# Side jobs in the rings of max and exponential scores, and exponentials of two banks, in a fused attention kernel

## The chip, the cores and the metric

The kernel runs on one NeuronCore of one Trainium2 chip. The metric is device time in microseconds (us), taken as the median of several executions. The core has TensorE (PE; PEld is its weight load), VectorE (DVE), ScalarE (ACT), GpSimd (POOL) and SyncE (SP, which only issues transfers here). TensorE writes into PSUM, which has eight banks of 512 float32 columns over 128 partitions; VectorE and ScalarE read it.

## The reference

The input x has 16 sequences of 512 rows and 128 columns. Three layers follow each other:

```
x = x + 0.5 * moe(layernorm(x))        # 8 experts, top 2, capacity 193
x = x + attention(layernorm(x))        # 16 heads of 8 columns
x = x + 0.5 * moe(layernorm(x))
```

Attention computes, for each sequence and head, scores = q k' / sqrt(8) + slope * (-|i - j|), masked to j <= i, softmax over j, the product with v, and then the output projection with its bias. Everything is float32 outside; inside the kernel q and k are carried as three bfloat16 parts each.

## The kernel before

`macaron` runs `moe_layer`, `attention`, `moe_layer`. The change is in `attention` alone, which is written as one `walk` that every engine follows with its own callbacks. The walk has steps b from -3 to 16, unrolled. In step b the exponentials and values of sequence b are computed, the maxima of sequence b+1, the projections of queries and keys of sequence b+2, and the layer norm of sequence b+3. A step has two halves (hf), one for each half of the head pairs, and a half has 22 places n.

At each place stands, in this order:

- a max unit M(n) of sequence b+1 (`take_max_scores`): TensorE writes scores into one bank, VectorE takes the row maxima with one tensor_reduce (`find_max`, L1119);
- at 18 of the 22 places (`EXP_AT`: n = 0 to 3, 5 to 8, 10 to 13, 15 to 18, 20, 21) an exponential unit E of sequence b (`take_exp_scores`): TensorE writes transposed scores into one bank, from which the maxima have been subtracted, and ScalarE writes their exponentials to SBUF (`exponentiate`, L1017);
- a step of preparation: the splits of q and k on POOL, or the layer norm on VectorE, POOL and ScalarE. The four normalised tiles of ScalarE (L1073) stand at places 8 to 11 of the second half;
- a side job (`SIDE_WORK`). First half: project_q at 2, shift_hi at 4, turn_o1 at 9, project_k at 12, turn_o at 14, output at 17, project_v at 21. Second half: shift_lo at 4, turn_o0 at 9, turn_h at 14. VectorE reads the results of turn_o0, turn_o1 and output, ScalarE those of the other seven. For each, TensorE writes a bank and the reader copies it on;
- a weighing of values (`weigh_values`, `PV_AT`): P(3) of the half before at place 4, P(0) at 9, P(1) at 14, P(2) at 19. After P(3) ScalarE copies the sums out (`copy_values`, L1027).

PSUM holds 3 banks for max units, 3 for exponential units, one for the values (`pv_ps`) and one for all side jobs (`side_ps`). Each step counts its units from 0, and unit m uses bank m modulo 3: a step has 44 max units and 36 exponential units. TensorE's wait before unit m is for the read of the unit that used the bank last. A side job waits on TensorE until the side job before it has been read (`side_read`); its reader waits for `turned`. The order of work on each engine is the order of the walk, so an instruction that waits holds back all behind it on its engine. The order is written out by hand in the dictionaries above; no planner is involved.

Results of shift_hi and shift_lo go by SP's transfers into the q operand (`place_shift`), for exponentials one half later. project_q and project_k are split on POOL (`split`, L820 to L830), stored to DRAM by SP (`store_parts`) and read back (`stack`) for the maxima of the step after.

The lines that the steps below name: L900 and L904 max scores, L926 and L935 exponential scores, L951 values, L963 turn_h, L965 project_q and project_k, L971 project_v, L978 the shifts, L983 turn_o, L986 output, L992 turn_o0 and turn_o1 (all on TensorE); L1039 v, L1045 h, L1050 the copies of q and k, L1060 the shift's, L1063 turn_o's (all on ScalarE); L1161 and L1163 turn_o0 and turn_o1, L1130 and L1136 the layer norm's statistics (on VectorE).

Of the kernel before, what the change touches and what calls it, by code (L numbers as in the profile page):

```python
# [580 lines left out]

MAX_UNITS = 22
# [85 lines left out]
def attention(nc, x, consts, ops):  # L668
# [12 lines left out]
    with ExitStack() as ctx:  # L681
# [58 lines left out]
        turned = sem("turned")  # L740
        side_read = sem("side_read")
        rden_done = sem("rden_done")
        NM, NE, NV = HALVES * MAX_UNITS, HALVES * EXP_UNITS, HALVES * NPV


        order = [what for g in SIDE_WORK for what in g.values()]

        def present(b, what):

            if not isinstance(b, int):  # L750
                return True
# [5 lines left out]
        L = len(order)  # L757
        before = {-3: 0}
        for n in range(-2, NSEQ + 2):
            before[n] = before[n - 1] + sum(present(n - 1, what) for what in order)  # L760

        def use(b, what):

            here = order[:order.index(what) + 1]
            if isinstance(b, int):
                return before[b] + sum(present(b, w) for w in here)
            return b * L + (before[2] - 2 * L + len(here))

# [13 lines left out]
        def there(b):  # L782
            return not isinstance(b, int) or 0 <= b < NSEQ
# [22 lines left out]

        def dve_splits(b, which):
# [3 lines left out]
        def split(eng, ops_of, passed, b, par, half, what):  # L811

            s, n = int(what[-2] == "k"), int(what[-1])
            if n == 0:
                eng.wait_ge(side_read, use(b - 2, "project_k" if s else "project_q"))
# [18 lines left out]
        def _(sp):  # L834
# [8 lines left out]
            def stack(b, par, half, hf):  # L843

                pairs = slice(hf * PAIRS // 2, (hf + 1) * PAIRS // 2)
                if after(b, 1):
                    sp.wait_ge(exp_out, (b - 2) * NE + (hf + 1) * NE // 2)
# [9 lines left out]
            def place_shift(b, par, half, hf):  # L857

                sp.wait_ge(side_read, use(b if hf else b - 1, "shift_hi" if hf else "shift_lo"))
# [21 lines left out]
        def _(pe):  # L881
            def take_max_scores(b, par, half, hf, n):

                i, heads = max_unit(n)
                m = hf * MAX_UNITS + n
# [3 lines left out]
                if m >= RING:  # L889
                    pe.wait_ge(max_read, b * NM + (m - RING + 1))  # L890
                elif after(b, 0):
                    last = max(k for k in range(NM) if k % RING == m % RING)
                    pe.wait_ge(max_read, (b - 1) * NM + (last + 1))
                before_block = i * BLOCK
                width = before_block + BLOCK
                for c, hh in enumerate(heads):
                    r, at = HP * hf + hh, c * width
                    if i > 0:
                        for low in (0, SIDE):
                            nc.tensor.matmul(max_ps[m % RING][low:low + BLOCK, at:at + before_block],  # L900
                                             q_st[par][low:low + FAR_ROW, r, before_block:width],
                                             k_st[par][low:low + FAR_ROW, r, 0:before_block], start=True, stop=True)
                    for low in (0, SIDE):
                        mm = nc.tensor.matmul(max_ps[m % RING][low:low + BLOCK, at + before_block:at + width],  # L904
# [4 lines left out]
            def take_exp_scores(b, par, half, hf, n):  # L909

                m = hf * EXP_UNITS + n
# [3 lines left out]
                if m >= RING:  # L915
                    pe.wait_ge(exp_done, b * NE + (m - RING + 1))
                elif after(b, 0):
                    last = max(k for k in range(NE) if k % RING == m % RING)
                    pe.wait_ge(exp_done, (b - 1) * NE + (last + 1))
                bank = exp_ps[m % RING]  # L920
# [19 lines left out]
            def weigh_values(b, par, hf, k):  # L940

                pe.wait_ge(exp_done, b * NE + (hf * EXP_UNITS + PV_UNITS[k][1]))
                if k == 0:
                    if hf > 0 or after(b, 0):
                        pe.wait_ge(pv_read, b * HALVES + hf)
                    if hf == 0:
                        pe.wait_ge(side_read, use(b - 1, "project_v"))
# [261 lines left out]
```

## Time and profile before

| | |
|---|---|
| median of 3 runs | 915.35 us (914.8 to 916.04) |
| the profiled execution | 917.0 us, of which the span from first to last instruction 915.2 us |
| TensorE busy | 810.6 us (89%), weight loads 459.3 us (50%) |
| VectorE busy | 700.6 us (77%) |
| ScalarE busy | 614.7 us (67%) |
| GpSimd busy | 383.3 us (42%) |
| granted TensorE clock, mean | 0.955 of full |

The first layer runs to about 160 us, attention from there to about 755 us, and the last layer to the end. A matmul is pipelined and its end is modelled, so the moments at which TensorE stands still are best read from the weight loads. In the timeline a row that says x4 joins four instructions that follow each other; the time is that of all four, and the idle time in brackets is what came before the first, with what ended it. "issue" there means that the profile shows no releaser.

### The profile page before, as it was taken

To read this page: it belongs to the slowest core of one execution; us is meant where nothing else is said; L and a number is where in the kernel's file an instruction comes from. 1 tells how busy PE (TensorE), PEld (TensorE's weight loads), DVE (VectorE), ACT (ScalarE), POOL (GpSimd) and SP (SyncE) were. 2 spreads that over 40 slices of the span, in tenths; PEclk is the share of its full clock that TensorE was granted. 3 is DMA by queue.
4 is the path that set the end of the run, shared out by engine and by line. 5 is a ranking of instruction groups with operands and counts; after the bars stand their busy time and mean duration, and the time that the engine had idled before them with its cause. 6 is when DMAs were issued, how large, how long until landed. Compare 5 with 4: busy or idle time off the path is not lost. (4 is left out here: it accounts for less than half of the span.)

```text
span 915.2 us, 30391 instructions
## 1 busy us (share of the span) xinstructions
PE 810.6 (89%) x11106; PEld 459.3 (50%) x11106; DVE 700.6 (77%) x2518; ACT 614.7 (67%) x1506; POOL 383.3 (42%) x582
## 2 busy tenths in 40 slices
PE   4999999268999999999999999999999976999997
PEld 2454554024555555555555555555556544545453
DVE  4999998348778777777777877877878414999996
ACT  3777776113777777777777777777777753777775
POOL 3788888322331231241242142143130002788787
PEclk9999999556999999999999999999999996999999
DMA  6600000232332232232242242132131001010111
GB/s 168 109 0 0 0 0 1 71 115 94 107 117 94 75 123 89 74 128 86 72 136 85 66 140 89 62 135 96 60 130 38 3 1 23 25 34 23 34 29 41
DMA packets 59091, 63.50 MB, mean 69 GB/s; under 512 B 8736, under 2 KB 52640, under 8 KB 58848
## 3 DMA queue, kind: packets, MB, share of 16 engines
q1 hardware_dynamic: 58976, 61.88, 21.2%
q8 instruction: 83, 1.36, 0.7%
q14 instruction: 32, 0.26, 0.1%
HBM read 32.24 MB, written 29.36 MB: 67 GB/s over the span
## 5 line engine op out<-in xcount | busy, mean ns | idle before, releaser
L1119 DVE TENSOR_REDUCE att_neg_max<-att_max 128x1 bf16<-128x512 f32 (+6 forms) x704 | 375.3, 589 | 119.8 <-PE att_max L904 116.7
L1017 ACT ACTIVATE att_probs<-att_exp 128x512 f32<-128x512 f32 x576 | 305.1, 600 | 99.6 <-PE att_exp L935 99.4
L900 PE MATMUL att_max<-att_k_st,att_q_st 51*64 51x448 bf16 (+6 forms) x1792 | 193.1, 287 | 25.0 <-DVE att_neg_max L1119 15.8
L926 PE MATMUL att_exp<-att_q_st,att_k_st 53*64 53x512 bf16 (+7 forms) x2048 | 196.3, 289 | 5.0 <-ACT att_probs L1017 4.4
L365 ACT ACTIVATE moe_scaled<-moe_hi,moe_gates 128x128 f32<-128x128 f32 x512 | 145.5, 369 | 68.1 <-PE moe_hi L312 65.0
L525 DVE SCALAR_TENSOR_TENSOR x<-moe_lo,moe_gates,x 128x128 f32 (+1 forms) x512 | 160.1, 338 | 14.2 <-PE moe_lo L306 13.3
L900 PEld LDWEIGHTS att_max<-att_k_st,att_q_st 51*64 51x64 bf16 x1792 | 93.9, 108 | 133.1 <-DVE att_neg_max L1119 89.2
L951 PE MATMUL att_pv<-att_probs,att_v 128*32 128x512 f32 (+7 forms) x2048 | 151.1, 411 | 0.9 <-ACT att_probs L1017 0.9
L904 PE MATMUL att_max<-att_k_st,att_q_st 64*64 64x64 bf16 x2048 | 148.6, 194 | 0.0
L820 POOL TENSOR_SCALAR att_parts<-att_qk 128x512 bf16<-128x512 f32 x31 | 19.1, 617 | 280.0 <-ACT att_qk L1050 280.0
L306 PE MATMUL moe_lo<-moe_we,moe_hT 128*128 128x512 f32 x256 | 136.2, 614 | 0.0
L312 PE MATMUL moe_hi<-moe_we,moe_hT 128*128 128x512 f32 x256 | 133.2, 602 | 0.0
L935 PE MATMUL att_exp<-bf_consts 64*64 64x128 bf16 (+1 forms) x1152 | 125.0, 212 | 0.0
L402 POOL TENSOR_TENSOR moe_part<-moe_scaled 128x256 f32<-128x256 f32 x128 | 93.9, 734 | 38.0 <-ACT moe_scaled L365 31.0
L904 PEld LDWEIGHTS att_max<-att_k_st,att_q_st 64*64 64x64 bf16 x2048 | 99.6, 110 | 0.0
L926 PEld LDWEIGHTS att_exp<-att_q_st,att_k_st 53*64 53x64 bf16 x2048 | 84.1, 106 | 17.4 <-ACT att_probs L1017 14.2
L951 PEld LDWEIGHTS att_pv<-att_probs,att_v 128*32 128x32 f32 x2048 | 55.3, 109 | 51.7 <-issue 33.1
L312 PEld LDWEIGHTS moe_hi<-moe_we,moe_hT 128*128 128x128 f32 x256 | 49.5, 193 | 62.9 <-issue 59.3
L395 POOL TENSOR_TENSOR moe_rstd<-moe_veps,f_consts 128x4 f32<-128x4 f32 x32 | 32.5, 1016 | 110.9 <-DVE moe_veps L454 108.1
L935 PEld LDWEIGHTS att_exp<-bf_consts 64*64 64x64 bf16 x1152 | 64.1, 106 | 10.2
L343 ACT ACTIVATE moe_hn<-x,moe_nmr,moe_rstd 128x128 f32 (+1 forms) x128 | 52.7, 493 | 16.6 <-DVE moe_nmr L459 16.5
L416 POOL TENSOR_TENSOR x<-x,moe_part 128x128 f32 (+1 forms) x128 | 58.5, 457 | 12.7 <-DVE x L525 12.5
(82 smaller groups left out, 955.9 us busy)
## 6 DMA issues: line engine op xcount, KB each, us to landing
qk_parts<-att_parts SPq DMA_DIRECT2D x32, 384.0 KB, 3.3
att_q_st<-qk_parts SPq DMA_DIRECT2D x64, 192.0 KB
att_k_st<-qk_parts SPq DMA_DIRECT2D x64, 192.0 KB
qk_parts<-att_parts SPq DMA_DIRECT2D x32, 256.0 KB, 2.8
x<-in_L_attn_x SPq DMA_DIRECT2D x16, 256.0 KB, 3.0
qk_parts<-att_parts SPq DMA_DIRECT2D x32, 128.0 KB, 3.4
out<-x SPq DMA_DIRECT2D x16, 256.0 KB, 2.3
moe_we<-in_L_ffn_We SPq DMA_DIRECT2D x2, 512.0 KB, 4.7
```

The costliest lines, as they stand in the source:

```text
L306: nc.tensor.matmul(lo_ps[t][:], hT[par][:, t * P:(t + 1) * P], we[:, 0:HE, :], start=True, stop=True).then_inc(lo_out, 1)
L312: nc.tensor.matmul(hi_ps[t % 2][:], hT[par][:, t * P:(t + 1) * P], we[:, HE:E, :], start=True, stop=True).then_inc(hi_out, 1)
L365: ins = nc.scalar.activation(scaled[t % 2][:, e, :], hi_ps[t % 2][:, e, :], ACT.Copy, scale=gates[par][:, t, HE + e:HE + e + 1])
L402: nc.gpsimd.tensor_tensor(part2[t % 2][:], scaled[t % 2][:, 0:2, :], scaled[t % 2][:, 2:4, :], ALU.add).then_inc(part_step, 1)
L525: nc.vector.scalar_tensor_tensor(out=xt(b, t), in0=lo_ps[t][:, e, :], scalar=gates[par][:, t, e:e + 1], in1=xt(b, t), op0=ALU.mult, op1=AL ...
L900: nc.tensor.matmul(max_ps[m % RING][low:low + BLOCK, at:at + before_block], q_st[par][low:low + FAR_ROW, r, before_block:width], k_st[par] ...
L904: mm = nc.tensor.matmul(max_ps[m % RING][low:low + BLOCK, at + before_block:at + width], q_st[par][low:low + SIDE, r, before_block:width], ...
L926: nc.tensor.matmul(bank[out_at:out_at + BLOCK, c:c + S - j * BLOCK], k_st[par][low:low + FINE_ROW, r, j * BLOCK:(j + 1) * BLOCK], q_st[par ...
L935: mm = nc.tensor.matmul(blocks[:, 0:step_to * len(parts) - step_to + 1:step_to, :], consts.ident_b[low:low + BLOCK, low:low + BLOCK], rows ...
L951: mm = nc.tensor.matmul(pv_ps[VW * hh:VW * (hh + 1), j * BLOCK:S], v[par][:, j, HP * hf + hh, :], probs[:, n, c:c + S - j * BLOCK], start= ...
L1017: nc.scalar.activation(probs[:, n, :], exp_ps[m % RING][:], ACT.Exp).then_inc(exp_done, 1)
L1119: nc.vector.tensor_reduce(neg_max[par][:, hf, heads[0]:heads[0] + len(heads), i], max_ps[m % RING][:, 0:len(heads) * width].rearrange("p ( ...
```

## The change

The bank of the side jobs is given up. turn_o0, turn_o1 and output (`DVE_READS`) take places in the ring of max units, and the other seven side jobs take places in the ring of exponential units, which gets that bank as its fourth. The places of both rings are numbered through the whole kernel (`max_at`, `exp_at`), and use k of a ring has bank k modulo 3 or modulo 4. TensorE waits, before each use, for the read of the use 3 or 4 places earlier. The semaphores `turned` and `side_read` are gone; side jobs count in `max_out` and `max_read` or in `exp_out` and `exp_done`. Where a side job needed another's result, and had it through the order of side jobs, it now waits for it by name. Both rings are one tensor each. Where two exponential units stand in successive places, the first of them even, ScalarE skips the first and does both with one instruction of 1024 columns after the second, and counts two. The bias product at the start goes to `pv_ps`.

```diff
-        RING = 3
-        max_ps = [ps(f"max{i}", [P, S]) for i in range(RING)]
-        exp_ps = [ps(f"exp{i}", [P, S]) for i in range(RING)]
+        MAX_RING, EXP_RING = 3, 4
+        max_ps = ps("max", [P, MAX_RING, S])
+        exp_ps = ps("exp", [P, EXP_RING, S])
         pv_ps = ps("pv", [P, S])
-        side_ps = ps("side", [P, S])
...
+        max_at, exp_at = {}, {}
+        for b in range(-3, NSEQ + 1):
+            walk(b, b % 2, b // 2, lambda c, par, half, hf, n: max_at.update({(c, hf, n): len(max_at)}),
+                 lambda c, par, half, hf, n: exp_at.update({(c, hf, n): len(exp_at)}), None,
+                 lambda c, par, half, what: (max_at if what in DVE_READS else exp_at).update(
+                     {(c, what): len(max_at if what in DVE_READS else exp_at)}))
...
+        def pairs_up(b, hf, n):
+
+            return (b, hf, n + 1) in exp_at and exp_at[b, hf, n] % 2 == 0 and (
+                exp_at[b, hf, n + 1] == exp_at[b, hf, n] + 1)
...
+            def wait_max_bank(key):
+
+                if max_at[key] >= MAX_RING:
+                    pe.wait_ge(max_read, max_at[key] - MAX_RING + 1)
+
+            def wait_exp_bank(key):
+
+                if exp_at[key] >= EXP_RING:
+                    pe.wait_ge(exp_done, exp_at[key] - EXP_RING + 1)
...
             def take_max_scores(b, par, half, hf, n):
...
-                if m >= RING:
-                    pe.wait_ge(max_read, b * NM + (m - RING + 1))
-                elif after(b, 0):
-                    last = max(k for k in range(NM) if k % RING == m % RING)
-                    pe.wait_ge(max_read, (b - 1) * NM + (last + 1))
+                wait_max_bank((b, hf, n))
...
             def side(b, par, half, what):
-                n = use(b, what)
-                if not isinstance(n, int) or n > 1:
-                    pe.wait_ge(side_read, n - 1)
+                if what in DVE_READS:
+                    wait_max_bank((b, what))
+                    side_ps = max_bank((b, what))
+                else:
+                    wait_exp_bank((b, what))
+                    side_ps = exp_bank((b, what))
...
             def exponentiate(b, par, half, hf, n):
-                m = hf * EXP_UNITS + n
-                act.wait_ge(exp_out, b * NE + (m + 1))
+                if pairs_up(b, hf, n):
+                    return
+                first = n - 1 if n > 0 and pairs_up(b, hf, n - 1) else n
+                act.wait_ge(exp_out, exp_at[b, hf, n] + 1)
...
-                nc.scalar.activation(probs[:, n, :], exp_ps[m % RING][:], ACT.Exp).then_inc(exp_done, 1)
+                count = n - first + 1
+                at = exp_at[b, hf, first] % EXP_RING
+                nc.scalar.activation(probs[:, first:n + 1, :], exp_ps[:, at:at + count, :], ACT.Exp).then_inc(
+                    exp_done, count)
```

## Rows read from the trace of the kernel before

**Rows 1.** Busy us of PE, PEld, DVE, ACT, POOL in 240-660; clock, DMA.

```profile
240.00:660.00 420.00, 386.58 (x7841) 234.96 (x7841) 328.89 (x738) 311.75 (x624) 113.31 (x121) 1.00 0.29 95
```

**Rows 2.** Table of waits, 240 to 660 us: us in total, times, longest.

```profile
POOL att_parts L820 <- ACT att_qk L1050: 221.9, 24, 14.7
...
ACT att_probs L1017 <- PE att_exp L935: 74.7, 99, 1.3
PEld att_max L900 <- DVE att_neg_max L1119: 66.3, 124, 0.8
...
PEld att_side L983 <- ACT att_qk L1050: 6.4, 12, 0.5
...
PEld att_side L978 <- ACT att_qk L1050: 5.8, 12, 0.5
```

**Rows 3.** Timeline (start, length, engine), end of step 5 and start of 6.

```profile
421.97 1.03 DVE L1119 TENSOR_REDUCE att_neg_max<-att_max 128x4 bf16<-128x512 f32 x2 [0.30 <-PE att_max L904]
422.15 1.09 ACT L1017 ACTIVATE att_probs<-att_exp 128x512 f32<-128x512 f32 x2 [0.90 <-PE att_exp L935]
...
422.78 0.14 PEld L900 LDWEIGHTS att_max<-att_k_st,att_q_st 51*64 51x64 bf16 x2 [0.61 <-issue]
...
423.20 0.14 PEld L926 LDWEIGHTS att_exp<-att_q_st,att_k_st 53*64 53x64 bf16 x2
...
423.45 0.14 PEld L926 LDWEIGHTS att_exp<-att_q_st,att_k_st 53*64 53x64 bf16 x2
...
423.84 0.30 PEld L965 LDWEIGHTS att_side<-att_hT,att_wq 128*128 128x128 f32 x2 [0.23 <-issue]
```

**Rows 4.** ScalarE, grouped: mean ns of an exponential and of two narrow copies.

```profile
L1017 ACT ACTIVATE att_probs<-att_exp 128x512 f32<-128x512 f32 x449 | 238.8, 599 | 74.7 <-PE att_exp L935 74.7
...
L1060 ACT ACTIVATE att_shift<-att_side x25: 249/266/266, 240.9 to 646.6; 32x128 bf16<-32x128 bf16 x25
...
L365 ACT ACTIVATE moe_scaled<-moe_hi,moe_gates 128x128 f32<-128x128 f32 x512 | 145.5, 369 | 68.1 <-PE moe_hi L312 65.0
```

**Rows 5.** Timeline, step 5, weight loads of shift_hi and shift_lo.

```profile
391.91 0.09 PEld L978 LDWEIGHTS att_side<-bf_consts,att_neg_max 128*32 128x32 bf16 x1 [0.49 <-ACT att_qk L1050]
...
409.64 0.09 PEld L978 LDWEIGHTS att_side<-bf_consts,att_neg_max 128*32 128x32 bf16 x1 [0.17 <-issue]
```

**Rows 6.** Timeline, exponentials 8 to 10, project_k's load and copy, step 5.

```profile
397.39 1.57 ACT L1017 ACTIVATE att_probs<-att_exp 128x512 f32<-128x512 f32 x3 [1.31 <-PE att_exp L935]
...
397.83 0.30 PEld L965 LDWEIGHTS att_side<-att_hT,att_wk 128*128 128x128 f32 x2
```

**Rows 7.** Timeline, second half of step 5, the stop before M4.

```profile
408.60 0.68 DVE L1119 TENSOR_REDUCE att_neg_max<-att_max 128x1 bf16<-128x512 f32 x1
...
409.33 0.11 PEld L900 LDWEIGHTS att_max<-att_k_st,att_q_st 51*64 51x64 bf16 x2 [0.59 <-DVE att_neg_max L1119]
```

**Rows 8.** Timeline, step 5, turn_o1 and VectorE's reads around; one 448-column read alone.

```profile
394.86 1.55 DVE L1119 TENSOR_REDUCE att_neg_max<-att_max 128x1 bf16<-128x448 f32 x3
...
395.29 0.42 PEld L992 LDWEIGHTS att_side<-f_consts,att_oT 128*128 128x128 f32 x4
...
410.72 0.61 DVE L1119 TENSOR_REDUCE att_neg_max<-att_max 128x1 bf16<-128x448 f32 x1
```

**Rows 9.** Timeline, second half of step 5, ScalarE ahead of turn_h's load.

```profile
415.12 0.60 ACT L1017 ACTIVATE att_probs<-att_exp 128x512 f32<-128x512 f32 x1 [0.56 <-PE att_exp L935]
...
416.48 0.49 ACT L1073 ACTIVATE att_hn<-x,att_nmr,att_rstd 128x128 f32<-128x128 f32 x1
...
417.08 0.42 PEld L963 LDWEIGHTS att_side<-f_consts,att_hn 128*128 128x128 f32 x4 [0.86 <-issue]
```

**Rows 10.** Timeline, weight loads of P(0) (three waits) and P(1) (one).

```profile
395.87 0.16 PEld L951 LDWEIGHTS att_pv<-att_probs,att_v 128*32 128x32 f32 x8 [0.17 <-issue]
...
417.67 0.16 PEld L951 LDWEIGHTS att_pv<-att_probs,att_v 128*32 128x32 f32 x8 [0.17 <-ACT att_probs L1017]
```

**Rows 11.** The side bank's view, 240 to 660 us: project_q's weight loads (first and last start).

```profile
L965 PEld LDWEIGHTS att_side<-att_hT,att_wq x24: 186/188/189, 254.8 to 626.8; 128*128 128x128 f32 x24
```

More of the change, by code:

```diff
@@ L580 @@
              (1, 8): "normalise0", (1, 9): "normalise1", (1, 10): "normalise2", (1, 11): "normalise3"}
+DVE_READS = ("turn_o0", "turn_o1", "output")
 MAX_UNITS = 22
@@ L739, in attention @@
         pv_read = sem("pv_read")
-        turned = sem("turned")
-        side_read = sem("side_read")
         rden_done = sem("rden_done")
-        NM, NE, NV = HALVES * MAX_UNITS, HALVES * EXP_UNITS, HALVES * NPV
-        order = [what for g in SIDE_WORK for what in g.values()]
+        NV = HALVES * NPV
         def present(b, what):
-            if not isinstance(b, int):
-                return True
             offset = {"turn_h": 3, "project_q": 2, "project_k": 2, "project_v": 1, "shift_lo": 1, "shift_hi": 0,
@@ L754, in present @@
             return 0 <= b + offset < NSEQ
[L757 to L767, printed above, removed]
         block = ctx.enter_context(nc.Block())
@@ L814, in split @@
             if n == 0:
-                eng.wait_ge(side_read, use(b - 2, "project_k" if s else "project_q"))
+                eng.wait_ge(exp_done, exp_at[b - 2, "project_k" if s else "project_q"] + 1)
                 if after(b, 0):
@@ L857, in place_shift @@
             def place_shift(b, par, half, hf):
-                sp.wait_ge(side_read, use(b if hf else b - 1, "shift_hi" if hf else "shift_lo"))
+                sp.wait_ge(exp_done, exp_at[(b, "shift_hi") if hf else (b - 1, "shift_lo")] + 1)
                 pairs = slice(hf * HP, (hf + 1) * HP)
@@ L909, in take_exp_scores @@
             def take_exp_scores(b, par, half, hf, n):
-                m = hf * EXP_UNITS + n
                 if n == 0:
                     pe.wait_ge(shift_in[par][hf], half * (SHIFT_DMAS * DMA) + SHIFT_DMAS * DMA)
[L915 to L920, printed above, removed]
+                wait_exp_bank((b, hf, n))
+                bank = exp_bank((b, hf, n))
                 parts = exp_unit(n)
@@ L964, in side @@
                 elif what in ("project_q", "project_k"):
-                    mm = nc.tensor.matmul(side_ps[:], w["wq" if what == "project_q" else "wk"][:], hT[par][:],
+                    pe.wait_ge(exp_done, exp_at[b - 1, "turn_h"] + 1)
+                    mm = nc.tensor.matmul(side_ps, w["wq" if what == "project_q" else "wk"][:], hT[par][:],
                                           start=True, stop=True)
                 elif what == "project_v":
+                    pe.wait_ge(exp_done, exp_at[b - 2, "turn_h"] + 1)
                     for j in range(NB):
@@ L984, in side @@
                 elif what == "output":
+                    pe.wait_ge(exp_done, exp_at[b, "turn_o"] + 1)
                     for t in range(T):
@@ L1001, in _ @@
             pe.wait_ge(bv_spread, 1)
-            nc.tensor.matmul(side_ps[:, 0:D], bv_cols[:], w["wo"][:], start=True, stop=True).then_inc(bias_out, 1)
+            nc.tensor.matmul(pv_ps[:, 0:D], bv_cols[:], w["wo"][:], start=True, stop=True).then_inc(bias_out, 1)
             pe.wait_ge(bias_ready, 1)
@@ L1023, in copy_values @@
                 if hf == 1:
-                    act.wait_ge(turned, use(b, "turn_o0"))
-                elif after(b, 0):
-                    act.wait_ge(turned, use(b, "turn_o1"))
+                    act.wait_ge(max_out, max_at[b, "turn_o0"] + 1)
+                elif b > 0:
+                    act.wait_ge(max_out, max_at[b, "turn_o1"] + 1)
                 nc.scalar.activation(oT[:], pv_ps[:], ACT.Copy).then_inc(pv_read, 1)
             def side(b, par, half, what):
-                if what in ("output", "turn_o0", "turn_o1"):
+                if what in DVE_READS:
                     return
-                act.wait_ge(turned, use(b, what))
+                act.wait_ge(exp_out, exp_at[b, what] + 1)
+                side_ps = exp_bank((b, what))
                 if what == "project_v":
@@ L1158, in side @@
                     c = b - 1 if hf else b
-                    dve.wait_ge(turned, use(b, what))
-                    heads = side_ps[:].rearrange("p (t h c) -> p t h c", t=T, c=VS)
+                    last = (b, "turn_o1") if hf == 0 else (b - 1, "turn_o0")
+                    if last in max_at:
+                        dve.wait_ge(max_read, max_at[last] + 1)
+                    heads = side_ps.rearrange("p (t h c) -> p t h c", t=T, c=VS)
                     nc.vector.reciprocal(rden[:].unsqueeze(3), heads[:, :, :, HD:HD + 1]).then_inc(rden_done, 1)
```

60 lines of the change are left out of this document (32 added, 28 removed).

## The prediction

> **What bounds the kernel now.** I read the busy windows first, then the table of waits, then the timeline of one step. In the steady part of attention [rows 1] TensorE is busy 386.6 of 420 us, VectorE 328.9, ScalarE 311.8, and the TensorE clock is at its upper level throughout. So TensorE's order of work sets the length of a step, and a wait costs time only where TensorE stands still for it. ScalarE stands idle mostly for TensorE's exponential scores, 74.7 us [rows 2]. The reverse waits are small and repeat once or a few times a step: 66.3 us for reads of max banks, 6.4 and 5.8 us for the copies of project_k (L983) and project_q (L978). Sixteen sequences run through here; a steady step takes 33.8 us (the 24 weight loads of 12 project_q jobs, two in a row each, start from 254.8 to 626.8, so 372.0/11, [rows 11]); the timeline rows are of step 5, from 389 to 423, and of the start of step 6. I write M0 to M21 for the max units of a half, E0 to E17 for its exponential units, Q, H, K, O, T for project_q, shift_hi, project_k, turn_o, turn_h, and "load" for a weight load on PE.
>
> **The rings, place by place.** The diff's two dictionaries number the uses of each ring. Counting along `walk`: a steady step has 47 uses of the max ring and 43 of the exp ring. 43 is odd, so the even places, at which a joined pair may begin, fall differently in odd and even steps. Odd steps join (1,2) (5,6) (7,8) (9,10) (13,14) (15,16) in the first half and (0,1) (2,3) (5,6) (7,8) (9,10) (12,13) (14,15) (16,17) in the second; even steps join (0,1) (4,5) (6,7) (8,9) (12,13) (14,15) (16,17) and (1,2) (4,5) (6,7) (8,9) (10,11) (13,14) (15,16). In all 226 pairs of 576 units.
>
> **Price of a join.** One exponential lasts 0.60 us [rows 4], two in a row 1.09 [rows 3], so the second adds 0.49. No row shows 1024 columns. Upper bound 1.09 (no gain at all). Lower bound 0.92: the 128-column copy from PSUM at L365 takes 0.369, (0.60-0.369)/384 x 512 = 0.32 more for the second bank. The nearest same-engine copy of few columns is L1060, 0.266, which gives (0.60-0.266)/384 = 0.87 ns a column and 0.60+0.44 = 1.04. I take 1.04, because no scale operand is in it. A join saves ScalarE 0.05 us, but its first half starts only when the second is there, and both banks come free together.
>
> ScalarE is busy 74% of the stretch [rows 1], so this saving alone is off the path. The Trainium skill (Perfetto Trace Analysis, "Optimizing Scalar/DVE Operations") gives ScalarE some 51 ns of access overhead per PSUM instruction and says grouping helps a saturated engine; it adds that where the engine is not saturated but causes bubbles elsewhere, breaking instructions up may be better. By its first sentence 226 joins would be worth 11.5 us, an estimate from that page; its second speaks against this change, and the busy shares of [rows 1] put this kernel under the second.
>
> **Part by part, for a steady step (+ is a gain).**
>
> 1. *Seam between steps.* Before, the bank of unit m is m modulo 3, restarted at every step, and a step has 44 units: M0 uses the bank of the M20 two places earlier. VectorE starts M20's read at 421.97 and takes 0.68 for such a one [rows 3, 7], so ends at 422.65, and M0's load is at 422.78, after 0.61 us of idle [rows 3]. Afterwards M0 asks for M19, long read; M1 asks for M20, M2 for M21 as now. Alone this lets M2 load at 423.05 (both reads end at 421.97+1.03 = 423.00, a semaphore takes 0.05, see 4) and E2 right behind at 423.07 instead of 423.45: 0.38, which Q (423.84) would keep. But now E15 and E16 (even step ending) form a pair that can't start before 422.15: it ends 423.19, and E1, which needs E15's bank, loads at 423.23 instead of 423.20: -0.03. After an odd step the pair (16,17) starts at about 422.42, ends 423.46, and E2 loads at 423.50 instead of 423.45: -0.05. So the seam's gain is eaten.
>
> 2. *H no longer waits for Q's copy.* PE's loads idle 0.49 before its own. In the other half, where there is no such copy ahead, the same load (shift_lo) has 0.17 before it: +0.32 [rows 5].
>
> 3. *O no longer waits for K's copy*: its load idles 6.4/12 = 0.53 for it [rows 2], of which 0.17 comes before such a load anyway [rows 5]: +0.36. Its new need, E9's bank, is free by 399.4 in either case.
>
> 4. *turn_o1 and turn_o0 take max places.* They now need the read of M7. That is the first of three reads starting at 394.86 and takes 0.61, so 395.47; a semaphore reaches PE's load in 0.05 (read ends 408.60+0.68, load 409.33, [rows 7]): 395.52 instead of 395.29 [rows 8], -0.23, twice a step: -0.46. VectorE's queue behind it loses nothing: it reads M8 and M9 until 396.41, before it can take turn_o1 anyway; POOL and SP are not in it. `output` asks for M15's read, over by then: 0. The unit that takes turn_o1's bank next is M12, behind the values' job, M10 and M11, while VectorE goes to turn_o1 at once after 396.41: 0.
>
> 5. *K in odd steps.* K's place is four behind E7, and E7 is joined to E8. ScalarE has E8 from 397.39 [rows 6], the pair ends 398.43, K's load goes from 397.83 to 398.48: -0.65. Queued behind it on TensorE: M13, E11, M14, O, all later by as much; POOL's splits and SP's transfers start later too but have slack: POOL idles 221.9 us for K's and Q's copies [rows 2]. Even steps join (6,7): done long before, 0.
>
> 6. *T.* ScalarE runs E8, a normalise, E9, a normalise: from 415.12 to 416.97, and T's load follows at 417.08 [rows 9]. Odd: pair (7,8) 1.04, then two normalises: 0.04 less. Even: one normalise moves ahead of (8,9), which starts some 0.3 later than E8 (two such units load 0.25 apart, [rows 3]): about 0.15 less. E11 in odd steps waits for E7's bank to 416.2 (415.12+1.04), ahead of T's own wait: hidden while that wait stands.
>
> 7. *No price.* The stop before M4 of the second half (0.59, [rows 7]) is VectorE's: it reads M1 and M2 between the layer norm's statistics; the fourth exp bank frees E3 earlier but M4 still waits: 0. Extra waits on PE (Q, K, V, output): the values' load shows the same 0.17 idle behind a job whether it carries three waits or one [rows 10]: 0 to 0.05 each, I take 0. Copies of h, o, v wait on the same events under other names. The extra wait on VectorE is for a read a half-step old: 0.
>
> **The sum.** Odd step, whose seam follows an even one: -0.03 +0.32 +0.36 -0.46 -0.65 +0.04 = -0.43. Even: -0.05 +0.32 +0.36 -0.46 +0.15 = +0.32. Seven odd steps (1 to 13): -3.0. Six even (2 to 12): +1.9. Step 0 is an estimate of the same kind (no O, no turn_o1; its K is behind a pair too; its seam has no exponentials): +0.4+0.3-0.65-0.2 = -0.1. Step 14 (no Q, K, T, and no bn_stats before M4) is an estimate: +0.25 at the seam, where VectorE alone sets the pace, -0.46, and +0.35 because no bn_stats holds M4 there but only E3, which gets its bank sooner: +0.1. Step 15 runs exponentials alone; the fourth bank gains about 0.3 on the way, but the last four units come as pair and single behind the last values' job: 1.04+0.49 instead of some 1.09 [rows 3]: -0.2. The first and last layer are untouched. In all -3.0+1.9-0.1+0.1-0.2 = -1.3, so slower by 1.3: span 915.2 to 916.5, the profiled run 917.0 to 918.3. The profiled run lies 1.65 above the median of 915.35; the difference goes onto the median: **916.6 us**.
>
> **The rivals.**
> - *A wash, as summed*: four small terms of either sign cancel. 916.6, between 913.6 and 917.2. Chance 0.50. For it: every term is read from a stall that repeats in each step.
> - *Slower: joined exponentials hold banks longer than I count.* (This is what the second sentence cited from the Trainium skill would lead to.) Place: K in eight steps, E1/E2 at fourteen seams, and E11 ahead of T. If a join lasts past 1.09 or its release reaches TensorE later, each 0.1 us costs 0.1 x (8+14+13) = 3.5 us; it decides from about 1.06 us a join on, where the sum passes 917.2. With +0.06: 916.6+2.1 = 918.7. Extra waits at 0.05 x 4 x 15 = 3 us would add up there. Chance 0.37.
> - *Faster: the joins' waits don't reach TensorE*, because the pairs start earlier against TensorE's order than in the trace of before. Then the seam keeps 0.38 x 14 = 5.3 and K its 0.65 x 8 = 5.2: 916.6-10.5 = 906. Half of that, 911, if only K is spared. Against it: ScalarE's idle in front of E8 and E16 is TensorE's doing [rows 3, 6]. Chance 0.10.
> - *Faster by ScalarE's saving*: were ScalarE the bound, 226 x 0.05 = 11 us off, 904. Against it 74% busy. Chance 0.03. That the joins don't come about is no case: both rings are one tensor each, so places 2k and 2k+1 of four adjoin.
>
> **How the numbers follow.** No change that can be told from measurement means within 0.2%, 913.5 to 917.2; with the wash at 0.5, that gets 0.50, slower 0.37, faster 0.13. The wash's bounds (a join of 0.92 gives +1.6 us, extra waits cost up to 3 us) and most of the slower case lie between 913.0 and 919.5; I leave out the faster cases beyond and the slow tail, together 0.2.
>
> **What would show it.** After: 350 exponential instructions in place of 576, the joined at 1.04; H's and O's waits for copies gone from the table; turn_o1 and turn_o0 with an idle of some 0.2 for VectorE; K's load in odd steps 0.6 late behind a joined exponential and not in even ones, so step lengths alternate near 34.2 and 33.5; the 0.61 before M0 gone but Q's load no earlier. Wrong if K doesn't wait, if the seam is gained, or if steps don't alternate.

## The result, and the profile after

Slower. The changed kernel takes 920.19 us (median of 5 runs, 918.28 to 921.75) against 915.34 us (5 runs, 913.5 to 916.04) for the kernel before on the same chip: ratio 1.0055, 95% interval 1.0037 to 1.0073. The forecast was 916.6 us in a range of 913.0 to 919.5, so the time lies 0.7 us above the range, in the direction of the "slower" rival. A second measurement of the changed kernel (below) gave 919.02 us and a ratio of 1.0043 [1.0024, 1.0061]; by itself it would lie inside the range. Either way the changed kernel is 4 to 5 us slower, where 1.3 were forecast: the direction came out, the size didn't. Two executions at far longer times (1037.0 us of the kernel before, 1835.57 us of e2 below) are left out of the ratios.

| us | before | after |
|---|---|---|
| median of the runs | 915.34 | 920.19 |
| profiled execution / its span | 917.0 / 915.2 | 918.28 / 916.5 |
| attention (first max scores loaded to start of last output read) | 561.9 | 569.3 |
| steady steps (first max read of one to that of the next) | 33.8 | 34.3 and 33.55 in turn |
| exponential instructions | 576 | 350 |

The two profiled executions differ by only 1.3 us, the very sum forecast. That agreement is worth nothing. It hides 7.4 us more in attention behind some 3 us less in each of the two other layers, which the change doesn't touch. The first of them ended sooner, with more of TensorE's upper clock in it. From 150 us to just before the end of that layer, the busy windows of the kernel before show a granted clock of 0.62, between the two levels of 1.2 and 2.4 GHz (0.5 and 1.0) (columns: us, then busy us and instructions of PE, PEld, DVE, ACT, POOL, then clock, DMA share, GB/s):

```profile
150.00:193.00 43.00, 16.33 (x44) 6.85 (x44) 15.60 (x61) 12.68 (x37) 18.19 (x29) 0.62 0.20 67
```

The same windows of the kernel after, three microseconds shorter, show 0.70:

```profile
150.00:190.00 40.00, 14.72 (x42) 6.35 (x41) 15.11 (x57) 11.78 (x33) 17.13 (x26) 0.70 0.20 68
```

That this is chance shows in the other profiles of this study, whose kernels share that layer: the first load of max scores (timeline of TensorE's weight loads) came at 192.27 before, at 189.22 and 190.82 in the two profiles of the changed kernel, and in two further kernels, e6 and e9 below, at

```profile
187.77 0.13 PEld L905 LDWEIGHTS att_max<-att_k_st,att_q_st 51*64 51x64 bf16 x2 [4.63 <-DMA att_k_st<-qk_parts]
```

```profile
193.55 0.13 PEld L904 LDWEIGHTS att_max<-att_k_st,att_q_st 51*64 51x64 bf16 x2 [6.70 <-DMA att_k_st<-qk_parts]
```

The same holds for the last layer: from the start of the last output read the span goes on for 161.0 us before, 157.9 after, and 160.9 in the second profile of the changed kernel. So from here on I compare stretches of attention in traces, and whole kernels only by medians and ratios.

**The join does what it says.** Groups by line and form, kernel after, 240 to 660 us (busy us, mean ns of one | idle before them, and what ended it):

```profile
L1027 ACT ACTIVATE att_probs<-att_exp 128x1024 f32<-128x1024 f32 x175 | 174.9, 1021 | 85.2 <-PE att_exp L935 51.2 <-issue 32.6
L1027 ACT ACTIVATE att_probs<-att_exp 128x512 f32<-128x512 f32 x99 | 58.0, 593 | 10.2 <-PE att_exp L935 10.2
```

1.021 us for two banks, where I took 1.04 and where two single ones in a row take 1.09 [rows 3]: 0.07 saved a join. ScalarE is busy 300.0 us of this stretch instead of 311.8 [rows 1]; 11.8 us of its work are gone, and the kernel is slower.

**The steps alternate.** Timeline of TensorE's weight loads, kernel after: project_q's at the start of steps 5, 6 and 7.

```profile
388.31 0.30 PEld L969 LDWEIGHTS att_exp<-att_hT,att_wq 128*128 128x128 f32 x2 [0.23 <-ACT att_probs L1027]
...
422.64 0.30 PEld L969 LDWEIGHTS att_exp<-att_hT,att_wq 128*128 128x128 f32 x2 [0.23 <-issue]
...
456.16 0.30 PEld L969 LDWEIGHTS att_exp<-att_hT,att_wq 128*128 128x128 f32 x2 [0.23 <-ACT att_probs L1027]
```

34.33 us for step 5, 33.52 for step 6 (the table above counts from first max read to first max read, which divides the seam a little differently). The cause of the odd step's extra is where it was expected. Timeline of step 5, ScalarE and PE's loads, in answer to [rows 6]:

```profile
395.68 1.94 ACT L1027 ACTIVATE att_probs<-att_exp 128x1024 f32<-128x1024 f32 x2 [2.16 <-PE att_exp L935]
...
396.75 0.30 PEld L969 LDWEIGHTS att_exp<-att_hT,att_wk 128*128 128x128 f32 x2 [0.77 <-ACT att_probs L1027]
...
397.92 0.69 ACT L1062 ACTIVATE att_qk<-att_exp,att_bk_col 128x512 f32<-128x512 f32 x1 [0.30 <-PE att_exp L969]
```

Two joins run back to back, (7,8) and (9,10). ScalarE stood idle 2.16 us before the first, for TensorE; it ends at 396.70, and project_k's load, which wants E7's bank, has stood 0.77 us for it.

**The waits have moved, not gone.** Table of waits, kernel after, 240 to 660 us (total us, times, longest), in answer to [rows 2]:

```profile
PEld att_max L905 <- DVE att_neg_max L1130: 83.4, 186, 1.0
ACT att_probs L1027 <- PE att_exp L935: 61.3, 50, 2.2
ACT att_probs L1027 <- issue: 32.6, 31, 1.8
PEld att_max L998 <- DVE att_neg_max L1130: 9.8, 25, 0.4
PEld att_exp L926 <- ACT att_probs L1027: 8.2, 19, 0.5
...
PEld att_exp L969 <- ACT att_probs L1027: 6.2, 13, 0.8
PEld att_exp L966 <- ACT att_probs L1027: 5.3, 7, 0.8
```

The waits of turn_o and shift_hi for the copies of project_k and project_q, 12.2 us, are not in the table any more. In their place stand 9.8 us of turn_o0/turn_o1 (L998) for VectorE's reads; the rows of exponential scores, project_q and project_k, and turn_h that wait for exponentials are 19.7 us (8.2 + 6.2 + 5.3), and TensorE's idle for max banks has grown from 66.3 us to 83.4. Before, exponentials held loads of that ring up for 6.1 us, as the same table of the kernel before shows:

```profile
PEld att_exp L926 <- ACT att_probs L1017: 6.1, 12, 0.5
```

### The profile page after: what moved, and what is told of

The parts are those of the page before. It is cut to its first block and busy times, and to the rows that moved or that the text cites. A ratio compares the mean times of both kernels' runs of the same rounds, so it can differ in the third digit from the quotient of the medians.

```text
span 916.5 us, 30408 instructions
## 1 busy us (share of the span) xinstructions
PE 806.1 (88%) x11106; PEld 447.8 (49%) x11106; DVE 699.9 (76%) x2518; ACT 601.2 (66%) x1280; POOL 383.8 (42%) x582
## 5 line engine op out<-in xcount | busy, mean ns | idle before, releaser
L1027 ACT ACTIVATE att_probs<-att_exp 128x1024 f32<-128x1024 f32 (+1 forms) x350 | 289.4, 870 | 129.2 <-PE att_exp L935 87.2
L905 PE MATMUL att_max<-att_k_st,att_q_st 51*64 51x448 bf16 (+6 forms) x1792 | 196.7, 288 | 27.3 <-DVE att_neg_max L1130 14.2
```

The costliest lines, as they stand in the source:

```text
L905: nc.tensor.matmul(bank[low:low + BLOCK, at:at + before_block], q_st[par][low:low + FAR_ROW, r, before_block:width], k_st[par][low:low + F ...
L1027: nc.scalar.activation(probs[:, first:n + 1, :], exp_ps[:, at:at + count, :], ACT.Exp).then_inc(exp_done, count)
```

## The experiments

Two questions: do the joins or the side jobs' places cost the time, and would the banks do more elsewhere? Each kernel was timed in five rounds beside the kernel before. Line numbers shift by one where a line is gone.

**The places without the joins** (e1_no_joins), from the kernel after:

```diff
 def pairs_up(b, hf, n):
-    return (b, hf, n + 1) in exp_at and exp_at[b, hf, n] % 2 == 0 and (
-        exp_at[b, hf, n + 1] == exp_at[b, hf, n] + 1)
+    return False
```

> The changed kernel with every exponential by itself again (576 instructions); side jobs keep their places in the rings. Theory (joins hold two banks until the later one is read, and TensorE stands at project_k, at the seam, and in the last three steps; the places alone are a net gain): from the steps before 13, 0.38 at the seam, 0.31 for shift_hi, 0.44 for turn_o, less 2 x 0.25 for turn_o1 and turn_o0, is +0.6 a step; 905 to 909 us, against 920.2 for the changed kernel. Rival (the places of side jobs in the rings, or the extra waits on TensorE, cost what was lost): 914 us or more, project_k's load late as before. Second rival (the loss lies outside attention, in clock or start): no change from 920.

901.26 us, ratio 0.9874 [0.9855, 0.9893]: faster than both kernels, and 3.7 us below the range expected. Set against the ratios of the changed kernel, 1.0055 and 1.0043, the joins cost 0.0169 to 0.0181 of the kernel before, about 16 us, and the places and the fourth bank bring 1.3%. Its project_q loads, from the groups by form, 240 to 640 us:

```profile
L968 PEld LDWEIGHTS att_exp<-att_hT,att_wq x24: 186/188/189, 249.1 to 614.0; 128*128 128x128 f32 x24
```

Two loads a job, so 12 jobs and (614.0 - 249.1)/11 = 33.17 us a step, 0.6 below before. Against the kernel before, the stretches from one side job's load to the next show the seam 0.38 shorter, shift_hi 0.31, turn_o 0.44, and turn_o1 and turn_o0 0.25 longer each: -0.63 together. Step 15, in which only exponentials are left, is 2.7 us shorter, where I had reckoned with 0.3 for the fourth bank. That was the first sign that the end of attention was mis-sized.

**Joins only inside aligned groups of four** (e2_joins_within), from the kernel after: no pair (3,4), (7,8), (11,12), nor (15,16).

```diff
-            return (b, hf, n + 1) in exp_at and exp_at[b, hf, n] % 2 == 0 and (
+            return (n % 4 != 3 or n > 15) and (b, hf, n + 1) in exp_at and exp_at[b, hf, n] % 2 == 0 and (
```

> The changed kernel, but a join only where both exponential units stand at neighbouring places of the walk, so none across a weighing of values: (3,4), (7,8), (11,12), (15,16) are left single. Theory (a join costs where its first half waits through a job of about 1 us): project_k is no longer held, the E1/E11/E15 stops of 0.4 to 0.5 go, (16,17) still delays E2 by 0.05 and keeps the seam's gain away after odd steps: 908 to 912 us. Rival (any join costs, through its length of 1.02 us): within 2 us of the changed kernel's 920. Rival (joins are worth ScalarE's saving once they are short): faster than the kernel without joins.

903.12 us, ratio 0.9878 [0.9858, 0.9897]: as fast as no joins at all, and 5 us below what I expected. In the steady part odd steps lose (7,8) and (15,16) of the first half and (7,8) of the second, even steps only (15,16) of the second; 186 of 226 joins stay. Odd steps are 32.68 us, even ones 33.56 (from first max read to first max read), on average 33.12:

```profile
L969 PEld LDWEIGHTS att_exp<-att_hT,att_wq x24: 186/188/189, 250.4 to 614.8; 128*128 128x128 f32 x24
```

The trace shows why odd steps gain on e1: behind a unit that doesn't start a pair, ScalarE does its normalise steps first, so turn_h comes 0.48 us sooner. The seam into an even step gives this back, as the pair (16,17) of the odd step before holds the bank that E2 needs: that seam is 0.1 us longer than in the kernel before, and the other one, whose E15 isn't joined any more, 0.4 shorter. So a join isn't bad by itself: it is a matter of which unit of TensorE's order wants the held bank.

**Max banks numbered through the steps** (e3_max_through), the seam alone, from the kernel before:

```diff
-                m = hf * MAX_UNITS + n
+                m = b * NM + hf * MAX_UNITS + n
...
-                if m >= RING:
-                    pe.wait_ge(max_read, b * NM + (m - RING + 1))
-                elif after(b, 0):
-                    last = max(k for k in range(NM) if k % RING == m % RING)
-                    pe.wait_ge(max_read, (b - 1) * NM + (last + 1))
+                if m >= RING:
+                    pe.wait_ge(max_read, m - RING + 1)
```

> The kernel before, with one thing changed: max units are numbered through the whole kernel and use bank m modulo 3, so that M0 of a step asks for the bank of M19 instead of M20's. Side bank, exp ring of 3 and single exponentials stay. Theory: M0 starts 0.4 to 0.7 earlier; E2 still asks for E17's bank (read at about 423.24, so its load comes at 423.29 instead of 423.45): 0.16 a step, 15 seams, 912 to 914 us. Rival (VectorE is late anyway at the seam): 915.3, M0 earlier but project_q not.

913.01 us, ratio 0.9989 [0.9974, 1.0004]. The steps are 33.64 us instead of 33.80 in the trace, which over 14 seams would be 2.2 us. The interval doesn't exclude no change, so the whole kernel alone doesn't show it.

**Four max banks, three exponential banks** (e4_rings_4_3), without joins:

```diff
-        MAX_RING, EXP_RING = 3, 4
+        MAX_RING, EXP_RING = 4, 3
```

> The changed kernel without joins, and with the fourth bank given to the max ring instead: max 4, exp 3, side jobs in the same rings. Theory (without joins TensorE stands mostly for VectorE's reads, the 0.4 to 0.9 stops at M3, M4, M8, turn_o1, turn_o0, and hardly for ScalarE): turn_o1's wait of 0.25 goes twice a step, M4 of the second half waits for M0's read instead of M1's (1 us less), exp stops come back by 0.2 at project_k: 2 us a step below the kernel before, 885 to 898 us. Rival (ScalarE's ring is the one that needs depth, since seven side jobs share it): above the kernel without joins and rings of 3 and 4.

885.43 us, ratio 0.9692 [0.9665, 0.9718], at the lower end of the range. Groups by form, 240 to 640 us, now with 13 jobs of project_q:

```profile
L968 PEld LDWEIGHTS att_exp<-att_hT,att_wq x26: 186/188/189, 247.5 to 633.6; 128*128 128x128 f32 x26
```

(633.6 - 247.5)/12 = 32.18 us a step, 1.0 less than with the fourth bank in the other ring. The waits of e1 between 240 and 640 us:

```profile
PEld att_max L904 <- DVE att_neg_max L1129: 87.1, 192, 1.1
```

and those of e4 in the same stretch:

```profile
PEld att_max L904 <- DVE att_neg_max L1129: 55.2, 100, 0.8
PEld att_exp L925 <- ACT att_probs L1026: 31.1, 88, 0.5
PE att_exp L965 <- ACT att_hn L1084: 11.4, 13, 0.9
```

TensorE waits 32 us less for max banks and pays with 31 us of waits for exponentials, yet is 12 us faster over these steps. So the sums of this table don't price a wait: the loads run beside the matmuls, and no row says how much of a wait a matmul covers. What does price it is each stretch from one side job's load to the next, e4 against e1 in steps 5 to 7: 0.48 us less up to turn_o1 and 0.26 up to turn_o0, 0.55 less in front of shift_lo, where M4 stands, 0.25 less between the last two values' jobs, against 0.20 more up to project_k and 0.35 more at the seam. That is -0.99 a step, the whole difference. Set against e7 below, the fourth max bank shortens these stretches by 1.54 us a step and the missing exponential bank lengthens them by 0.55, though as many microseconds of waits came as went.

**project_k spared** (e5_k_free), from the kernel after: no pair (7,8) in the first half.

```diff
-            return (b, hf, n + 1) in exp_at and exp_at[b, hf, n] % 2 == 0 and (
+            return (hf, n) != (0, 7) and (b, hf, n + 1) in exp_at and exp_at[b, hf, n] % 2 == 0 and (
```

> The changed kernel, but E7 and E8 of the first half are never joined (8 joins fewer of 226). Theory (project_k, four places behind E7, stands for that join in the odd steps and in step 0): project_k's load is 0.65 to 0.68 us earlier in each, so 5.2 to 5.4 us below the changed kernel of the same runs, odd steps 33.6 instead of 34.3, even steps 33.55 as before. Rival (turn_o behind it waits then for the join (9,10), or the length of a step is set elsewhere): less than 2 us.

914.2 us, ratio 1.0003 [0.9979, 1.0026]; the changed kernel took 919.02 in the same runs, so -4.8. Odd steps are 33.62, even ones 33.55: nearly the whole alternation is this one pair.

**Joins up to sequence 12** (e6_joins_to_12), from the kernel after:

```diff
-            return (b, hf, n + 1) in exp_at and exp_at[b, hf, n] % 2 == 0 and (
+            return b < 13 and (b, hf, n + 1) in exp_at and exp_at[b, hf, n] % 2 == 0 and (
```

> The changed kernel with joins only up to step 12; steps 13, 14 and 15 have single exponentials. Theory (in the last steps, where no normalised rows hold turn_h and no max scores pace TensorE, every stop behind a join is exposed; the traces of the changed kernel and of the one without joins differ by 2.1, 1.1 and 4.1 us there): 7 us below the changed kernel of the same runs, all of it after the start of step 13. Rival (the end is longer only because TensorE's clock fell before the output job, 0.9 us): 1 us or less.

911.3 us, ratio 0.9962 [0.9943, 0.9982], and 7.7 below the changed kernel of the same runs. The last three of sixteen sequences hold 7.7 of the some 16 us that joins cost. With them single, the kernel is faster than before. Turn_o's loads of steps 13 and 16 in e6 (groups by form, first and last start of each):

```profile
L988 PEld LDWEIGHTS att_exp<-f_consts,att_o x4: 138/140/143, 666.6 to 666.9; 128*128 128x128 f32 x4
...
L988 PEld LDWEIGHTS att_exp<-f_consts,att_o x4: 138/142/143, 745.5 to 745.8; 128*128 128x128 f32 x4
```

78.9 us, against 81.4 in the kernel before (from 670.22 to 751.62) and 85.5 in the changed kernel's second profile:

```profile
L988 PEld LDWEIGHTS att_exp<-f_consts,att_o x4: 138/140/143, 669.8 to 670.1; 128*128 128x128 f32 x4
...
L988 PEld LDWEIGHTS att_exp<-f_consts,att_o x4: 139/140/143, 755.3 to 755.6; 128*128 128x128 f32 x4
```

**Three and three** (e7_rings_3_3), without joins, one bank unused:

```diff
-        MAX_RING, EXP_RING = 3, 4
+        MAX_RING, EXP_RING = 3, 3
```

> No joins, side jobs in the rings, but exp ring of 3 like the max ring: seven banks in use with the values', the eighth idle. Theory (single exponentials hardly need the fourth bank in a steady step, since M4 and turn_o1 stop for VectorE; max scores need it): 902 to 909 us, within 7 us of the kernel with 3 and 4 (901), and 17 us or more above the one with 4 and 3 (885). Rival (the gain of both is that of an eighth bank, wherever it is): 915 us, no better than the kernel before.

912.39 us, ratio 0.9966 [0.9947, 0.9985]: a miss, 3.4 us above the range given, and nearer to the rival's 915.

```profile
L968 PEld LDWEIGHTS att_exp<-att_hT,att_wq x24: 186/188/189, 252.6 to 623.5; 128*128 128x128 f32 x24
```

33.72 us a step. So the side jobs' places alone gain some 0.1 us in a steady step (33.8 before); a fourth exponential bank is worth 0.55 us a step on top (0.20 in front of project_k, 0.35 at the seam) and 2.9 us in step 15, a fourth max bank 1.54 us a step. The rival was right that an eighth bank is needed, and wrong that it is the same wherever it is. I had held the exponential bank for nearly idle, since the kernel before waits just 6.1 of 420 us for exponentials (the row shown above). But there the exponentials had three banks for themselves.

**The changed kernel again** (e8_after_again), unchanged:

> The changed kernel itself, for comparison within the same set of runs: 918 to 921 us; steps of 34.3 and 33.55 us by turns, as in its first trace.

919.02 us, ratio 1.0043 [1.0024, 1.0061]; steps 34.30 and 33.55. In the traces attention lasts 567.1 us here, 569.3 in the first profile, 561.9 before.

**turn_h two places later** (e9_turn_h_16), on e4:

```diff
-    {4: "shift_lo", 9: "turn_o0", 14: "turn_h"},
+    {4: "shift_lo", 9: "turn_o0", 16: "turn_h"},
```

> The kernel without joins and with max ring 4, exp ring 3, and one more edit: turn_h stands at place 16 of the second half instead of 14, behind a weighing of values and two more units, so that ScalarE has finished the four normalised tiles when TensorE comes to it. Theory (what costs time is what TensorE stands still for; its stand before turn_h is 11.4 us over 12 steps by the profile of the kernel without this edit, 0.9 a step): 0.5 to 0.9 us a step less, 8 to 13 us below the 885 of that kernel against the same kernel before, 873 to 878 us. Rival (ScalarE sets the pace there, and the stand only moves to the exponentials behind): within 3 us of 885.

874.4 us, ratio 0.9559 [0.9531, 0.9587]. TensorE comes to turn_h before ScalarE's normalise steps are through: 11.4 us in 13 jobs in e4's table above. Two places later that row is gone from the table, and a step is 31.31 us:

```profile
L968 PEld LDWEIGHTS att_exp<-att_hT,att_wq x26: 186/188/190, 248.4 to 624.1; 128*128 128x128 f32 x26
```

This is the fastest kernel of the study, 39 us below the kernel before in the same runs (913.54).

## Why the prediction was wrong

Its mechanism, joins that hold banks, was right, and its steps 1 to 12 came out nearly so; what failed is the sum's treatment of the last steps, 13 to 15, in which stops behind joins were put at nothing. The lengths below are those of stretches from one side job's or values' job's load to the next, changed kernel against the kernel before. Point by point:

**1, seam.** -0.12 after odd steps and -0.08 after even ones, for -0.05 and -0.03. "So the seam's gain is eaten" is right: without joins the same seam gives 0.38, exactly the figure given for it alone. Loads at the start of step 6, kernel after, in answer to [rows 3]: M0 doesn't wait any more, but M2 waits 0.18, and E2 behind it 0.38 for the pair (16,17).

```profile
421.77 0.11 PEld L905 LDWEIGHTS att_max<-att_k_st,att_q_st 51*64 51x64 bf16 x2 [0.18 <-DVE att_neg_max L1130]
...
422.28 0.11 PEld L926 LDWEIGHTS att_exp<-att_q_st,att_k_st 53*64 53x64 bf16 x2 [0.38 <-ACT att_probs L1027]
```

**2 and 3, shift_hi and turn_o.** +0.31 and +0.44 for +0.32 and +0.36. Shift_hi's load has 0.17 of idle as shift_lo's had [rows 5]:

```profile
389.90 0.09 PEld L983 LDWEIGHTS att_exp<-bf_consts,att_neg_max 128*32 128x32 bf16 x1 [0.17 <-issue]
```

**4, turn_o1 and turn_o0.** -0.25 each for -0.23. (With four max banks, e4, turn_o1 comes 0.23 sooner than in the kernel before and turn_o0 0.02, so there their places cost nothing.)

**5, project_k.** -0.68 in odd steps for -0.65, 0 in even ones; its price in the whole kernel, 4.8 us in e5, agrees with eight such steps at 0.65 = 5.2.

**6, turn_h.** +0.01 and +0.11 for +0.04 and +0.15.

Odd steps came to 0.5 us longer for 0.43, even ones to 0.25 shorter for 0.32. Over steps 1 to 12 the trace shows 1.4 us more where the prediction had 0.7 (6 x 0.43 - 6 x 0.32). That is the mis-sizing of the steady part: 0.7 us. (The recorded terms of an odd step add up to -0.42, not -0.43, and the lower bound of a join is 0.91 by its own rows; neither matters.)

**The last steps.** Here the sum fails:

| us longer than before | forecast | first profile | second (e8) |
|---|---|---|---|
| start and step 0 | 0.1 | 0.75 | -0.67 |
| steps 1 to 12 | 0.7 | 1.42 | 1.43 |
| step 13 | 0.43 | 1.34 | 1.34 |
| step 14 | -0.1 | 1.13 | 1.14 |
| step 15 | 0.2 | 1.40 | 1.40 |
| final values' job | in step 15 | 0.49 | 0.49 |
| what follows it | 0 | 0.88 | 0.07 |
| sum | 1.3 | 7.4 | 5.2 |

Each step is counted up to the load of its last values' job at place 19 of the second half. The rows in the middle agree between the two profiles to 0.01 us; the first and the last one don't, and both lie where the granted clock moves. From about 190 us to the project_q of step 1 it was 0.75 on average before (190.0 to 254.8), 0.77 after (187.0 to 252.6) and 0.82 in the second profile (188.8 to 252.8).

The failed step is that step 13 was summed as an odd step like the rest, and steps 14 and 15 with no stop behind a join but the very last one. Part 6 puts it in words: "E11 in odd steps waits for E7's bank to 416.2, ahead of T's own wait: hidden while that wait stands". There is no turn_h in step 13, so the cover isn't there, and no layer norm either, for whose statistics VectorE kept the max unit ahead of shift_lo waiting (0.84 us in step 5). Kernel after, loads of step 13 that wait for exponentials:

```profile
679.15 0.09 PEld L983 LDWEIGHTS att_exp<-bf_consts,att_neg_max 128*32 128x32 bf16 x1 [0.57 <-ACT att_probs L1027]
...
686.00 0.11 PEld L926 LDWEIGHTS att_exp<-att_q_st,att_k_st 53*64 53x64 bf16 x2 [0.49 <-ACT att_probs L1027]
...
689.04 0.11 PEld L926 LDWEIGHTS att_exp<-att_q_st,att_k_st 53*64 53x64 bf16 x2 [0.50 <-ACT att_probs L1027]
```

The first is shift_lo, now four places behind E0, which is joined to E1; the second is E11, behind the pair (7,8); the third is E15, whose bank E11 had. E11 is joined to E12 here, since the missing turn_h shifts the places. The three stretches are 0.29, 0.30 and 0.22 us longer than before, in a steady odd step none of them is, and in e6, which has no joins here, none is either. The same three with the same lengths return in step 14, and turn_o there comes 0.19 late as well. In step 15 TensorE has less to do between two exponentials and runs into each join. Step 15, kernel after, loads of exponential scores and the last turn_o:

```profile
728.48 0.14 PEld L926 LDWEIGHTS att_exp<-att_q_st,att_k_st 53*64 53x64 bf16 x4 [0.84 <-ACT att_probs L1027]
...
730.39 0.42 PEld L988 LDWEIGHTS att_exp<-f_consts,att_o 128*128 128x128 f32 x4 [0.77 <-ACT att_probs L1027]
...
737.05 0.11 PEld L926 LDWEIGHTS att_exp<-att_q_st,att_k_st 53*64 53x64 bf16 x2 [0.95 <-ACT att_probs L1027]
...
741.05 0.14 PEld L926 LDWEIGHTS att_exp<-att_q_st,att_k_st 53*64 53x64 bf16 x4 [0.82 <-ACT att_probs L1027]
...
744.66 0.14 PEld L926 LDWEIGHTS att_exp<-att_q_st,att_k_st 53*64 53x64 bf16 x4 [0.77 <-ACT att_probs L1027]
...
747.68 0.14 PEld L926 LDWEIGHTS att_exp<-att_q_st,att_k_st 53*64 53x64 bf16 x4 [0.80 <-ACT att_probs L1027]
...
749.64 1.51 ACT L1027 ACTIVATE att_probs<-att_exp 128x1024 f32<-128x1024 f32 x2 [1.10 <-PE att_exp L935]
751.21 0.86 PEld L951 LDWEIGHTS att_pv<-att_probs,att_v 128*32 128x32 f32 x20 [1.60 <-ACT att_probs L1027]
```

Five loads of scores and the one of turn_o stop for 0.77 to 0.95 us. The kernel before has stops in this stretch too: two of 0.84 us, at 727.21 (the counterpart of the first row) and 740.97, and otherwise of 0.30 to 0.46 us, for one exponential instead of a pair, such as these (the same view, kernel before):

```profile
735.43 0.11 PEld L926 LDWEIGHTS att_exp<-att_q_st,att_k_st 53*64 53x64 bf16 x2 [0.35 <-ACT att_probs L1017]
...
737.71 0.14 PEld L926 LDWEIGHTS att_exp<-att_q_st,att_k_st 53*64 53x64 bf16 x4 [0.41 <-ACT att_probs L1017]
...
744.67 0.14 PEld L926 LDWEIGHTS att_exp<-att_q_st,att_k_st 53*64 53x64 bf16 x4 [0.33 <-ACT att_probs L1017]
```

From job to job, shift_hi comes 0.12 us later, turn_o1 0.46 sooner from the fourth bank, turn_o 0.36 later, and in the second half three stretches are 0.42, 0.48 and 0.48 longer; the net is 1.40 us. I had counted one stop, at the very end. That one was right: the final values' job waits 1.60 us for a join and a single, against 1.12 before, so 0.48 for the forecast's 0.44 (1.04 + 0.49 - 1.09). e6 is the proof: the last three sequences' joins cost 7.7 us, and with them single the last steps are shorter than before, not longer (78.9 us for 81.4).

Of what follows, 0.88 us, some 0.8 isn't the change's. The output job, kernel after:

```profile
756.55 1.95 PE L992 MATMUL att_max<-att_wo,att_o_fm 128*128 128x128 f32 x8 [0.78 <-ACT att_o_fm L1075]
```

It lasted 1.16 us before:

```profile
752.96 1.16 PE L986 MATMUL att_side<-att_wo,att_o_fm 128*128 128x128 f32 x8 [0.69 <-ACT att_o_fm L1063]
```

The granted clock from 756 to 760 was 0.58, near the lower level of 1.2 GHz, which the rows give as 0.5; in the second profile of the changed kernel the job took 1.13 us. Without the first and the last row of the table the measured sum is 5.8 us in both profiles and the forecast's 1.2, so 4.6 too small: 0.7 in the steady steps, 3.4 in steps 13 to 15, 0.5 in the final values' job, whose 0.44 the forecast had set against a gain of 0.3 in step 15. The medians say 4 to 5 us in all, 1 to 2 less than this; that the stretches outside these rows make up for it is not shown.

**Which rival.** The slower one named the right mechanism, held banks, but its condition was wrong. It asked for joins above 1.06 us; they last 1.021, and the kernel is slower all the same, because there are more places at which they reach TensorE than the 35 it counted, those of the last steps above all. Its sum of 918.7 us is the nearest of the four. Both faster rivals are refuted: the pairs' waits do reach TensorE (K, seams), and ScalarE's saving is real but off the path. The Trainium skill (Perfetto Trace Analysis, "Optimizing Scalar/DVE Operations") says that where ScalarE isn't saturated but causes bubbles on other engines, breaking instructions up may let work complete sooner. The runs agree: undoing the joins, which save 0.07 us each (1.09 - 1.021), made the kernel about 16 us faster. So the rule cited against the change deserved more weight than a rival's. It isn't the whole of it: e2 keeps 186 joins and is as fast as the kernel without any.

**Step 0.** Forecast: +0.4, +0.3, -0.65 and -0.2. Measured in the first profile, project_k's stretch is 0.69 longer and turn_o0's 0.25, as forecast, and turn_h's 0.11 shorter; the seam behind it loses 0.10, and shift_hi is 0.22 later (0.09 and 0.13 in two stretches), where I had +0.3. In the same place e1, without joins, shows the same 0.22, so it isn't the joins'. The rest of the first row of the table, 0.30 us less, lies before step 0, in the stretch with the changing clock. That row also holds 2.25 of the 13.3 us by which e1's attention is shorter than before.

**Not settled.** How much of the start's difference is the clock's and how much the change's, and why shift_hi comes later in step 0, I read from no single row.

## What to carry to other kernels

An instruction that joins two buffers holds both until its later end and starts only when the later input is there: count for each pair who asks for the first buffer next, and join only where that is far off, whatever the instruction saves. A sum over steady steps must be made again for the first and last ones: what covers a wait there, and how far apart uses of the ring lie, are different. When a bank comes free, try it in each ring: here the same bank was worth 0.55 us a step in one and 1.54 in the other, and the order of side jobs has to be looked at again afterwards (another 11 us, from 885.4 to 874.4).

## What the hardware showed beside this

- A ScalarE exponential over 1024 columns in two adjoining PSUM banks takes 1021 ns, one over 512 takes 593. The second bank costs 428 ns, 0.84 ns a column.
- In eleven profiles of programs that differ little up to there, the first max scores were loaded between 187.8 and 193.6 us; in the two of one and the same program at 189.2 and 190.8. The stretch before it had a granted clock of 0.62 in one and 0.70 in another, so a comparison of two profiled spans to better than some 3 us means nothing here.
- The same eight matmuls of the output job took 1.16 us in one profile and 1.95 in another with a granted clock of 0.58 around them. They follow a stop of 0.69 and 0.78 us, on the critical path, where nothing covers it.
